# First softmax: exponential in place in PSUM, in compact form

**Trace summary.** The page is one execution under the profiler, slowest core; times in us unless marked ns, Lnnn a source line. Parts: engine busy times, 40 slices in busy tenths (PEclk is TensorE's granted clock), DMA queues, the critical chain, the costliest instruction groups (busy, mean ns, idle before and its releaser), DMA issues.

```text
span 917.9 us, 23552 instructions
## 1 busy us (share of the span) xinstructions
PE 833.0 (91%) x7263; PEld 680.4 (74%) x7264; DVE 644.6 (70%) x1331; ACT 475.3 (52%) x1333; POOL 501.0 (55%) x1026
## 2 busy tenths in 40 slices
PE   4589999999999999999999999999759999999994
PEld 3366777777777767776777777677449999999994
DVE  3668887888888888888888888887525454544541
ACT  3346665566665665655666656665423343433441
POOL 1445555655556555556555565546335666666662
PEclk7789999999999999999999999999869999999998
DMA  6011111211111211112111111110001111111110
GB/s 213 27 34 46 41 40 41 61 50 41 38 38 48 55 50 38 38 38 63 49 41 38 38 54 54 45 38 16 22 24 36 35 40 34 40 40 35 39 40 17
DMA packets 49981, 40.74 MB, mean 44 GB/s; under 512 B 17728, under 2 KB 47362, under 8 KB 49954
## 3 DMA queue, kind: packets, MB, share of 16 engines
q1 hardware_dynamic: 45730, 31.84, 12.4%
q0 software_dynamic: 4224, 8.56, 3.0%
HBM read 25.14 MB, written 8.55 MB: 37 GB/s over the span
## 4 chain that ended last, share of the span: by engine, by line
PE 49%; DVE 22%; issue 9%; ACT 7%; DMA 6%; SPq 3%; POOL 2%; ACTq 0%; POOLq 0%; DVEq 0%
PE bank L1106 30%; PE bank L1113 8%; DMA mlp_raw<-in_mlp_w 4%; DVE mx L875 4%; DVE rot L952 4%; PE bank L1256 4%; DVE p0n L907 2%; ACT p L603 2%; DVE x L926 2%; ACT probs L662 2%; PE bank L1240 2%; PE bank L1090 2%; DVE bank L877 2%; DVE qk L937 2%; DVE att L885 1%
## 5 line engine op out<-in xcount | busy, mean ns | idle before, releaser
L463 POOL TENSOR_TENSOR rot<-qk,trig 128x256 f32<-128x256 f32 x64 | 58.5, 933 | 112.7 <-DVE qk L937 112.7
L875 DVE TENSOR_REDUCE mx<-bank 128x8 f32<-128x512 f32 x128 | 87.4, 683 | 8.2 <-PE bank L1240 4.1
L877 DVE TENSOR_TENSOR bank<-bank,mx 128x512 f32<-128x512 f32 x128 | 89.5, 700 | 4.4
L409 POOL TENSOR_TENSOR tick<-nhalf 1x1 f32<-1x1 f32 x261 | 53.8, 206 | 66.1 <-DVE probs L1056 42.1
L1106 PE MATMUL bank<-mlp_hi,dense_hi 128*128 x264 | 87.6, 335 | 1.4 <-DVE dense_lo L1050 1.1
L1113 PEld LDWEIGHTS bank<-cst,probs 128*128 128x128 f32 x512 | 58.9, 141 | 40.3 <-issue 24.3
L1106 PE MATMUL bank<-qkv_hi,x1hi 128*128 128x512 f32 x192 | 85.3, 444 | 0.0
L1106 PE MATMUL bank<-mlp_lo,dense_hi 128*128 x264 | 84.3, 321 | 0.0
L1113 PE MATMUL bank<-cst,probs 128*128 128x128 f32 x512 | 81.3, 282 | 2.8 <-ACT probs L688 2.5
L481 POOL TENSOR_TENSOR kexp<-ckT,cst 128x1024 f32<-128x1024 f32 x32 | 60.9, 1904 | 42.1 <-PE bank L1304 40.8
L417 POOL TENSOR_TENSOR rstd<-v,nhalf 128x1 f32<-128x1 f32 x129 | 72.7, 563 | 10.1
(11 more groups left out here) (221 smaller groups left out, 2449.5 us busy)
## 6 DMA issues: line engine op xcount, KB each, us to landing
xcT<-in_xcT SPq DMA_DIRECT2D x32, 192.0 KB, 2.4
vbd<-v_row SPq DMA_DIRECT2D x128, 34.0 KB, 1.9
mlp_raw<-in_mlp_w SPq DMA_DIRECT2D x32, 134.0 KB, 2.4
xin<-in_x SPq DMA_DIRECT2D x32, 128.0 KB
h_rows<-h SPq DMA_DIRECT2D x32, 128.0 KB, 1.8
vbd<-cv_row SPq DMA_DIRECT2D x128, 18.0 KB
cin<-in_ctx SPq DMA_DIRECT2D x32, 64.0 KB
mlp_lo<-in_qkv_w SPq DMA_DIRECT2D x2, 768.0 KB, 7.6
```

Source lines behind the costliest of these rows:

```text
L409: gp.tensor_tensor(tick[:, n:n + 1], nhalf[0:1, :], nhalf[0:1, :], ALU.add)
L463: gp.tensor_tensor(dst[:, :, lo:lo + HD // 2], src[:, :, hi:hi + HD // 2], trig[:, HD + lo:HD + lo + HD // 2].unsqueeze(1).to_broadcast([P ...
L875: ve.tensor_reduce(ms, s3, AX.X, ALU.max).then_inc(m_done, 1)
L877: ve.tensor_tensor(s3, s3, ms.unsqueeze(2).to_broadcast([P, HH, SEQ]), ALU.subtract).then_inc(done[h], 1)
```

**Old kernel.**

- median of 3 runs: 918.83 us
- profiled execution: 919.71 us, span 917.9 us
- TensorE matmul (PE) busy: 833.0 us (91%)
- VectorE (DVE) busy: 644.6 us (70%)
- ScalarE (ACT) busy: 475.3 us (52%)
- GpSimd (POOL) busy: 501.0 us (55%)
- chain that ended last, by engine: PE 49%, DVE 22%, issue 9%, ACT 7%, DMA 6%

**Task.**

```python
def _L0_xattn_ref(hidden_states, memory, W_mem, W_gate, b_gate, norm_w):
    memory_proj = jnp.einsum('bme,de->bmd', memory, W_mem)
    scores = jnp.einsum('bnd,bmd->bnm', hidden_states, memory_proj) / jnp.sqrt(jnp.float32(D))
    attn = jax.nn.softmax(scores, axis=-1)
    memory_context = jnp.einsum('bnm,bmd->bnd', attn, memory_proj)
    gate_input = jnp.concatenate([hidden_states, memory_context], axis=-1)
    gate = jax.nn.sigmoid(jnp.einsum('bnf,df->bnd', gate_input, W_gate) + b_gate)
    fused = hidden_states + gate * memory_context
    return _rmsnorm(fused, norm_w)
...
    x = rms_norm(hidden_states, ln_in_w)
    mixed = jnp.where(vm, x @ v_qkv, x @ l_qkv)
    ...
    hidden_states = residual + attn_out
    ...
    hidden_states = hidden_states + cctx @ cdense_w
    mi = rms_norm(hidden_states, ln_post_attn_w)
    v_out = jax.nn.silu(mi @ v_gate) * (mi @ v_up) @ v_down
    l_out = jax.nn.silu(mi @ l_gate) * (mi @ l_up) @ l_down
    hidden_states = hidden_states + jnp.where(vm, v_out, l_out)
```

**Patch.** ScalarE exponentiates all 128 rows of the compact scores with one instruction, and writes them back to where they lay in PSUM. VectorE multiplies each of the two 64x64 halves from PSUM by the reciprocal of its row sums and writes it into its diagonal block of p0n. The tile p0 goes, and the zeros are written once into p0n.

```diff
-        p0, p0n, p0T = sb("p0", P), sb("p0n", P), sb("p0T", P)
+        p0n, p0T = sb("p0n", P), sb("p0T", P)
...
-            gp.memset(p0[:, :], 0.0).then_inc(s_init, 1)
+            gp.memset(p0n[:, :], 0.0).then_inc(s_init, 1)
...
                 act.wait_ge(nmax0_done, j + 1)
                 after(act, p0n_done, j)
-                for b in range(2):
-                    r = slice(64 * b, 64 * b + 64)
-                    last = sc.activation(p0[r, r], B[0][r, 0:SEQ], ACT.Exp, bias=nmax0[r, :], accum_out=sum0[r, :])
-                last.then_inc(p0_done, 1)
+                sc.activation(B[0][:, 0:SEQ], B[0][:, 0:SEQ], ACT.Exp, bias=nmax0[:, :], accum_out=sum0[:, :]).then_inc(p0_done, 1)
...
                 ve.reciprocal(rs0[:, :], sum0[:, :]).then_inc(rs0_done, 1)
                 dve.wait_ge(rs0_done, j + 1)
                 after(dve, p0T_ready, j)
-                ve.tensor_tensor(p0n[:, :], p0[:, :], rs0[:, :].to_broadcast([P, P]), ALU.mult).then_inc(p0n_done, 1)
+                for b in range(2):
+                    r = slice(64 * b, 64 * b + 64)
+                    last = ve.tensor_scalar(p0n[r, r], B[0][r, 0:SEQ], rs0[r, 0:1], None, ALU.mult)
+                last.then_inc(p0n_done, 1)
```

**Estimate beforehand.** VectorE and TensorE were taken to lead in alternation, VectorE where the change acts, with TensorE limiting what arrives. 0.7 us a turn times 32 is 22 us, last stage unchanged: 896 us predicted, range 886 to 909.

**Effect.** New time over old: 0.975, so faster.

The changed kernel takes 894.93 us (894.5 to 895.88, 4 runs) beside 918.22 us before on the same chip: a ratio of 0.975, 95% interval 0.9735 to 0.9765, or 23.3 us less. The profiled execution has a span of 892.7 us, 25.2 us under the 917.9 us of before.

The account below looks back on a forecast made before the run.

Parts of the forecast that it names:

- Collision read from the page before: VectorE's p0n: 1.47 us, ending only after GpSimd's kexp product, against 0.29 us shortest, so mostly a collision over SBUF.
- What PSUM would do: At p0n on VectorE: the two halves read PSUM and were sized without a collision with GpSimd.
- Their price: VectorE's two p0n halves from PSUM: about 0.4 us for both, from a 64-column PSUM reduction of 0.22 us.
- TensorE's limit: TensorE is occupied until 403.2 and flips p0n only then; of VectorE's 1.4 us saved, copy_p0T comes 0.8 us earlier.
- The two gaps of TensorE: TensorE's idle gaps of 0.43 and 0.36 us in a turn, closed about when att ends 0.75 us earlier.
- The ceiling of 0.94 us a turn: Turn of 19.36 us with TensorE busy 18.42 us: it can give back at most about 0.94 us.
- The path and the sum: VectorE's sequence to att and the later path keep their length; att about 0.75 us earlier, 0.7 us a turn saved.
- ScalarE's part: One exponential and accumulator read (0.31 + 0.19 us) once instead of twice: sum0 comes about 0.4 us earlier.
- The other side: PSUM operand with SBUF scalar still waits for GpSimd, twice: p0n ends 403.1 or later, 920 us; no chance of its own.

**Why the prediction was right, with two steps off.**

**The main cause.** The kernel was 23.3 us faster (918.22 to 894.93 us) because the product that makes p0n stopped waiting for GpSimd. It read two inputs from SBUF while GpSimd's 1.9 us kexp product read SBUF too, and took 1.47 us, ending 0.15 us behind it. With GpSimd's product put behind it, and nothing else changed, the same product took 0.29 us and the kernel 895.95 us, beside 918.63 us before. With the change's two small products kept but their source moved from PSUM to SBUF they took 2.04 us, and the kernel 927.33 us. So it is the place of the source, not the size of the work. In the change itself the source in PSUM gave 12.9 us of the gain when the two exponentials were kept (905.73 us), and the single exponential the rest, on top of it.

The Trainium skill, page "SBUF — State Buffer", section "Who interferes with whom", says that a VectorE instruction with two SBUF inputs contends with a GpSimd instruction that reads SBUF, that a tensor_scalar can too in a 2-port mode, and that one with at most one SBUF input outside these modes doesn't. This case's traces agree: 1.47 us for the tensor_tensor from SBUF, 2.04 us for the pair of tensor_scalar from SBUF, 0.58 us for the pair from PSUM under the same kexp product. Whether the tensor_scalar from SBUF ran in such a mode no trace names.

**Collision read from the page before: right.** The forecast took the gap between the shortest p0n (0.29 us) and that of the turn (1.47 us), which ends only after kexp, as a collision. The undisturbed product took 0.291 to 0.294 us in all its 32 turns.

**What PSUM would do: right.** The forecast had the new products run under kexp without a wait; they did, none above 0.29 us.

**Their price: mis-sized.** The two were put at 0.4 us together, since a PSUM reduction of 64 columns took 0.22 us. They took 0.58 us, 0.28 us each. It cost no time, by the trace: VectorE still had 0.22 us to spare at copy_p0T. That this slack covered the error is luck; with two exponentials before the same pair it was used up.

**TensorE's limit: right.** The forecast had VectorE save 1.4 us, of which 0.8 us arrive, since TensorE can transpose p0n only after its other work. That transpose started 2.58 us behind the first exponential before and after, as the forecast had it. VectorE's next reduction came 1.18 us nearer to the exponential (2.43 to 1.25 us), and not 1.4 us, as the pair of products took 0.18 us more than forecast. copy_p0T, VectorE's copy of the transposed p0n, came 0.86 us nearer: 404.38 - 400.63 = 3.75 us before, 389.24 - 386.35 = 2.89 us after, where it waits 0.22 us for the transpose.

**The two gaps of TensorE: mis-sized.** The forecast had TensorE win back its idle time at two waits for VectorE, 0.43 us for p0T and 0.36 us for att. The first wait went and gave more than its idle time. From the start of the transpose of p0n to the start of weigh_self, its work behind the products with p0T, TensorE took 2.00 us before and 1.26 us after: 0.74 us. Part of what the wait cost had stood as work: the two products with p0T took 0.48 us behind the wait and 0.38 us without it. The second wait gave only 0.12 us (0.36 to 0.24 us), since TensorE's own work up to it came 0.74 us earlier and att 0.86 us earlier. That the two sums are close, 0.79 us and 0.86 us, is luck. The ceiling of 0.94 us a turn was worked out from idle time alone, and TensorE's busy time fell too (18.42 to 18.04 us in the turn).

**The path and the sum: right.** The forecast took its sum from VectorE's path to att, 0.75 us, and had the later path keep its length. copy_p0T to att took 3.56 us before and after. From TensorE's transpose of att to the next first exponential it took 11.58 us before and 11.62 us after. A turn went from 19.31 to 18.56 us on average: 0.75 us, forecast 0.7.

**ScalarE's part: real, but not needed.** Two exponentials in PSUM in place of one gave 905.73 us, some 10 us more than the change. With the one undisturbed product of 0.29 us instead of the pair of 0.58 us, the kernel with two exponentials took 895.95 us, since VectorE was again ready 1.24 us behind the first exponential (1.25 us after the change) and waited 0.22 us for TensorE's transpose. While p0n waited for GpSimd, the saving was worth nothing: with the two halves read from SBUF the kernel took 927.33 us with one exponential and 926.8 us with two.

**The other side: did not come.** The forecast's way to 920 us was that a PSUM source would wait for GpSimd as well. It didn't. With the source in SBUF one of the two products waited and the second came behind it, and the kernel took 927.33 us.

**What to carry to other kernels.**

When an operation of VectorE takes several times its shortest case and ends a fixed time behind a GpSimd operation wherever it started, suspect that it waits and does not work. Look at the two timelines before making it smaller: here two halves made the kernel 8 us slower. Two remedies had nearly the same worth, a source in PSUM together with the single exponential (23.3 us) and GpSimd's product put behind VectorE's short one with a single wait (22.7 us); the second needed only slack on GpSimd. Then ask which engine the result is for: here 0.86 of 1.18 us arrived. A second saving on the same path depends on the first: the single exponential was worth some 10 us behind the source in PSUM and nothing while the collision stood. And the idle time noted at a wait of TensorE can be less than what the wait costs: here it was 0.43 us, and 0.74 us came back.

**What the runs showed that was not expected.**

- The products from PSUM took 0.28 us each for 64 columns on 64 partitions, as long as the 0.28 us of the product that writes xW, for 128 columns on 128 partitions, which is also a tensor_scalar from PSUM. The halves from SBUF, of which only the first of a turn waits for GpSimd, had a median of 0.22 us (tensor_tensor) and 0.26 us (tensor_scalar).
- Of ScalarE's exponentials of 128x64 from PSUM, the one that writes PSUM took 0.289 us and the one that writes SBUF 0.317 us. The Trainium skill, page "ScalarE: Activation LUTs", section "Step-by-step: what each stage is for", calls PSUM the faster destination for ScalarE. The traces agree, by 0.03 us.
